# Eight images written out without barriers between them, with the first and last channel product in halves and the weights queued among the last kept groups

**Trace summary.** The page is one execution under the profiler, slowest core; times in us unless marked ns, Lnnn a source line. Parts: engine busy times, 40 slices in busy tenths (PEclk is TensorE's granted clock), DMA queues, the critical chain, the costliest instruction groups (busy, mean ns, idle before and its releaser), DMA issues. The chain is left out here.

```text
span 4050.7 us, 100464 instructions
## 1 busy us (share of the span) xinstructions
PE 3728.0 (92%) x43494; PEld 2640.3 (65%) x43494; DVE 2477.3 (61%) x3895; ACT 1726.2 (43%) x2706; POOL 0.2 (0%) x4
## 2 busy tenths in 40 slices
PE   2699989899898998989898998989989899899989
PEld 1384469745795458944598446974579545894459
DVE  4763587446773487733976358744677348771296
ACT  2550257313672137611575025731367213761156
POOL 0000000000000000000000000000000000000000
PEclk9899999999999999999999999999999999999999
DMA  8976448765587546864388644876558754783334
GB/s 221 284 194 237 178 140 259 244 224 183 155 262 241 197 157 210 266 236 180 129 256 250 239 178 145 258 246 220 186 156 259 244 190 164 209 264 124 135 118 156
DMA packets 522997, 829.81 MB, mean 205 GB/s; under 512 B 31888, under 2 KB 330896, under 8 KB 498960
## 3 DMA queue, kind: packets, MB, share of 16 engines
q1 hardware_dynamic: 519952, 822.82, 62.2%
q10 hardware_dynamic: 2560, 0.08, 0.0%
HBM read 537.58 MB, written 285.21 MB: 203 GB/s over the span
## 5 line engine op out<-in xcount | busy, mean ns | idle before, releaser
L752 PE MATMUL banks<-image,arena 128*128 128x512 f16 x6144 | 1345.3, 382 | 46.0 <-issue 39.0
L752 PEld LDWEIGHTS banks<-image,arena 128*128 128x128 f16 x6144 | 604.6, 99 | 784.9 <-issue 72.7
L886 DVE COPY image<-banks 128x512 f32<-128x512 f32 x128 | 88.5, 692 | 927.1 <-PE banks L752 927.1
L814 PE MATMUL banks<-taps_hi,arena 128*128 128x96 f16 (+2 forms) x9216 | 603.8, 204 | 49.8 <-DVE stage L1007 26.1
L849 ACT ACTIVATE image<-banks 128x512 f32<-128x512 f32 x128 | 76.5, 598 | 1256.2 <-PE banks L752 1256.2
L569 PE MATMUL banks<-dct_scaled,transposed 128*128 128x128 f32 x4096 | 551.2, 279 | 30.5 <-DVE image L608 30.3
L814 PEld LDWEIGHTS banks<-taps_hi,arena 128*128 128x128 f16 x9216 | 533.8, 100 | 57.1 <-issue 49.8
L814 PE MATMUL banks<-taps_lo,arena 128*128 128x96 f16 (+2 forms) x4608 | 551.8, 204 | 0.0
L569 PEld LDWEIGHTS banks<-dct_scaled,transposed 128*128 128x128 f32 x4096 | 506.8, 195 | 32.3 <-issue 32.3
L989 DVE TENSOR_TENSOR arena<-image,arena 128x512 f16<-128x512 f32 x512 | 353.6, 693 | 284.4 <-ACT image L869 284.0
L779 PE MATMUL banks<-transposed,idct_scaled 128*128 128x512 f32 x1024 | 522.2, 594 | 0.0
(11 more groups left out here) (105 smaller groups left out, 4309.9 us busy)
## 6 DMA issues: line engine op xcount, KB each, us to landing
image<-in_x SPq DMA_DIRECT2D x256, 512.0 KB, 6.8
arena<-a_split SPq DMA_DIRECT2D x256, 512.0 KB, 4.2
x_transposed<-transposed SPq DMA_DIRECT2D x512, 256.0 KB, 4.5
out<-stage SPq DMA_DIRECT2D x240, 512.0 KB, 4.5
arena<-x_transposed SPq DMA_DIRECT2D x72, 1024.0 KB, 4.8
stage<-in_x SPq DMA_DIRECT2D x28, 2048.0 KB, 8.2
transposed<-in_x SPq DMA_DIRECT2D x28, 2048.0 KB, 7.8
stage<-x_transposed SPq DMA_DIRECT2D x56, 1024.0 KB, 4.8
```

The costliest lines, as they stand in the source:

```text
L752: last = nc.tensor.matmul(bank, a_ring[:, k % 2, c, w_part, o * P:(o + 1) * P], Z16[:, :, c, x_part, k, :], start=(c == 0 and w_part == 0 ...
L814: nc.tensor.matmul(banks[r][:, at * C:(at + hi - lo) * C], h_ring[:, g % HSLOTS, s, u, at_row:at_row + P], t_part[:, r, lo * C:hi * C], st ...
```

**Timings so far.**

| what | value |
|---|---|
| time, median of 3 runs | 4061.59 us (4053.65 to 4063.03) |
| the profiled execution | 4052.53 us, its span 4050.7 us |
| TensorE busy | 3728.0 us, 92% of the span |
| VectorE busy, ScalarE busy | 2477.3 us (61%), 1726.2 us (43%) |
| granted TensorE clock, mean | 0.966 of full speed |
| DMA | 829.81 MB, 205 GB/s mean |
| weights (`arena<-a_split`), 512 KB each | 4.2 us from issue to landing, median of 256 |
| kept pairs (`x_transposed<-transposed`), 256 KB each | 4.5 us, median of 512 |
| loads for the statistics (`stage<-in_x`, `transposed<-in_x`), 2048 KB each | 8.2 and 7.8 us, medians of 28 |

**Task.**

```python
x: (8, 512, 512, 16)  weight: (512, 512, 16)  filters: (3, 3, 16, 16)  bias: (16,)

def _L0_conv_ref(x, weight):          # M is the 16 x 16 DCT matrix
    Ahat = jnp.einsum('Ddc,kc->Ddk', weight, M)
    Xhat = jnp.einsum('Ndnc,kc->Ndnk', x, M)
    Chat = jnp.einsum('Ddk,Ndnk->NDnk', Ahat, Xhat)
    return jnp.einsum('NDnk,kc->NDnc', Chat, M)

def _L1_conv_ref(x, filters, bias):   # 3 x 3, SAME, NHWC
    out = jax.lax.conv_general_dilated(x, filters, (1, 1), 'SAME',
                                       dimension_numbers=('NHWC', 'HWIO', 'NHWC'))
    return out + bias

x = x + _L0_conv_ref(_gn(x), weight)  # _gn: group norm, 8 groups of 2 channels, per image
x = x + _L1_conv_ref(_gn(x), filters, bias)
```

**Modification.** Semaphores are no longer cleared between images: every wait goes through `reach`, which adds what earlier images have counted (`past`), and the barrier at the end of an image is gone, as is the loop; each of the eight images has its own copy of the code. Where the barrier stood, single waits take its place (output stores and kept pairs before the buffers are loaded again; `c_out` and `f_lo` before the first product). From the second image on the first channel product runs in two halves, groups 0 to 31 after half of the forward groups are complete and groups 32 to 63 after all; the last channel product of every image runs in two halves that lie in banks of their own, each copied when it is done, and the first four backward transposes are issued between the waits for the two. The weights of channel 0 are queued after two of the last five kept pairs, those of channel 1 after two more. The diff below leaves out the places where only `wait_ge` became `reach`.

```diff
@@ -100,8 +100,8 @@
 class Tally:
 
 
-    def __init__(self, sem):
-        self.sem, self.n = sem, 0
+    def __init__(self, sem, before=0):
+        self.sem, self.before, self.n = sem, before, before
 
     def done(self, instruction):
         self.n += 1
@@ -207,6 +207,12 @@
         sem_range = range(min(nums), max(nums) + 1)
         assert len(sem_range) == len(sems)
 
+        past = {s.num: 0 for s in sems}
+
+        def reach(eng, of, n):
+
+            eng.wait_ge(of, past[of.num] + n)
+
         def end_block():
 
             nc.all_engine_barrier(sems_to_clear=sem_range)
...
@@ -672,38 +678,78 @@
             upto = NG if n == STEPS - 1 else min(max(F_EVERY * (n - F_AT + 1), 0), NG)
             return range(min(max(F_EVERY * (n - F_AT), 0), NG), upto)
 
+        Y_ALL = Y_TAPS + 1
+        SLOT_BLOCKS = [len(range(q, NB, QUADS)) for q in range(QUADS)]
+        SLOT_STORES = [len(range(r, STEPS, STAGES)) for r in range(STAGES)]
+
+        def image_done(last):
+
+            def add(n, *of):
+                for one in of:
+                    past[one.num] += n
+            add(C + 1, m_product, m_act, m_dve)
+            add(NG, b_transposed, b_copied, b_product, b_sum, c_norm, c_lo)
+            add(STEPS, c_product, c_out)
+            add(Y_ALL, y_dve)
+            add(3, y_pe)
+            add(1, y_act, x_moved)
+            add(2, pads_zero)
+            for q in range(QUADS):
+                add(RESTAGED * SLOT_BLOCKS[q], restage_in[q])
+            for r in range(STAGES):
+                add(16 * SLOT_STORES[r], stored[r])
+            add(A_LOADED * (C // 2), *a_in)
+            if not last:
+                add(NG, f_transposed, f_product, f_hi, f_lo)
+                add(NG // 2, f_even, f_odd)
+                add(X_LOADED, *x_in)
+                add(16 * UNITS // 2, *stat_loaded)
+                add(X_DONE, x_dve)
+                add(2, x_pe)
+                add(1, x_act)
+                add(KEPT * (NG // XTS), *xt_kept)
+
         LOAD_AT = {min(n for n in range(STEPS) if split_goal(n) >= 8 * (i + 1)): i for i in range(UNITS)}
         STAT_AT = {1 + 3 * i // 2: i for i in range(UNITS)}
 
-        def image(b, following):
+        WHOLE, EARLY, LATE = slice(0, NG), slice(0, NG // 2), slice(NG // 2, NG)
+
+        def image(b, following, first):
 
             with nc.Block() as block:
                 beside = Forward(F_BANKS, 2, True)
 
                 @block.sync
                 def _(sp):
+                    if not first:
+                        for r in range(STAGES):
+                            reach(sp, stored[r], 0)
                     if following is not None:
                         load_unit(sp, x[following], 0)
+                    if not first:
+                        for i in range(XTS // 2):
+                            reach(sp, xt_kept[i], 0)
+                    if following is not None:
                         load_unit(sp, x[following], 1)
                     for k in range(2, C):
-                        sp.wait_ge(m_product, k - 1)
+                        reach(sp, m_product, k - 1)
                         load_a(sp, k)
                         if following is not None and k - 2 in STAT_AT and STAT_AT[k - 2] + 2 < UNITS:
-                            sp.wait_ge(x_dve, GROUPS * (STAT_AT[k - 2] + 1))
+                            reach(sp, x_dve, GROUPS * (STAT_AT[k - 2] + 1))
                             load_unit(sp, x[following], STAT_AT[k - 2] + 2)
                     if following is not None:
-                        sp.wait_ge(x_dve, GROUPS * UNITS)
+                        reach(sp, x_dve, GROUPS * UNITS)
                     restage(sp, 0)
                     restage(sp, 1)
-                    sp.wait_ge(m_product, C)
+                    reach(sp, m_product, C + 1)
                     for j in range(2, NB):
                         if j >= QUADS:
-                            sp.wait_ge(b_sum, GB * (j - QUADS + 1))
+                            reach(sp, b_sum, GB * (j - QUADS + 1))
                         restage(sp, j)
 
                     def store(n, w0, w1):
                         h = n % HALVES
-                        sp.wait_ge(c_out, n + 1)
+                        reach(sp, c_out, n + 1)
                         dst = out[b, 2 * P * h:2 * P * (h + 1), w0:w1, :]\
                             .rearrange("b (i r) w k -> i (b r) (w k)", r=2)
                         src = out_stage[:, n % STAGES, 0:2 * (w1 - w0) * C].rearrange("p (r w) -> p r w", r=2)
@@ -714,7 +760,7 @@
                         for h in range(HALVES):
                             n = HALVES * j + h
                             if following is not None and n in LOAD_AT:
-                                sp.wait_ge(c_lo, 8 * (LOAD_AT[n] + 1))
+                                reach(sp, c_lo, 8 * (LOAD_AT[n] + 1))
                                 load_natural(sp, x[following], LOAD_AT[n], x_in)
                             store(n, w0, w1)
                             if following is not None and n + 1 < STEPS:
@@ -722,43 +768,65 @@
                                     keep(sp, kept)
                                     kept += 1
                     if following is not None:
-                        sp.wait_ge(c_product, STEPS)
-                        load_a(sp, 0)
-                        load_a(sp, 1)
+                        for k in range(2):
+                            for _ in range(2):
+                                keep(sp, kept)
+                                kept += 1
+                            reach(sp, c_product, STEPS)
+                            load_a(sp, k)
                         while kept < NG // 2:
                             keep(sp, kept)
                             kept += 1
-                        all_kept(sp)
-                        for i in range(2):
-                            sp.wait_ge(a_in[i], A_LOADED * (C // 2))
-                    for r in range(STAGES):
-                        sp.wait_ge(stored[r], 16 * len(range(r, STEPS, STAGES)))
-
-                def m_copy(k, o):
-                    src = ps[:, CHUNKS * (k % 2) + o, :].rearrange("p (g u n) -> p g u n", u=2, n=TH)
-                    return Zm[:, :, o // 2, :, o % 2, k, :], src
+                    else:
+                        for r in range(STAGES):
+                            reach(sp, stored[r], 16 * SLOT_STORES[r])
+
+                def m_bank(k, o, part):
+                    if k == C - 1:
+                        at = o % 2 * BANK // 2
+                        return ps[:, CHUNKS + (2 if part == LATE else 0) + o // 2, at:at + BANK // 2]
+                    return ps[:, CHUNKS * (k % 2) + o, part.start * TW:part.stop * TW]
+
+                def m_copy(k, o, part):
+                    src = m_bank(k, o, part).rearrange("p (g u n) -> p g u n", u=2, n=TH)
+                    return Zm[:, part, o // 2, :, o % 2, k, :], src
 
                 @block.tensor
                 def _(pe):
-                    for k in range(C):
-                        if k >= 2:
-                            pe.wait_ge(a_in[k % 2], A_LOADED * (k // 2))
-                            pe.wait_ge(m_act, k - 1)
-                            pe.wait_ge(m_dve, k - 1)
+                    def m_products(k, part):
                         for o in range(CHUNKS):
-                            bank = ps[:, CHUNKS * (k % 2) + o, :].rearrange("p (g n) -> p g n", n=TW)
+                            bank = m_bank(k, o, part).rearrange("p (g n) -> p g n", n=TW)
                             for c in range(CHUNKS):
                                 for w_part, x_part in ((0, 0), (0, 1), (1, 0)):
                                     last = nc.tensor.matmul(bank, a_ring[:, k % 2, c, w_part, o * P:(o + 1) * P],
-                                                            Z16[:, :, c, x_part, k, :],
+                                                            Z16[:, part, c, x_part, k, :],
                                                             start=(c == 0 and w_part == 0 and x_part == 0),
                                                             stop=(c == CHUNKS - 1 and w_part == 1))
-                        last.then_inc(m_product, 1)
+                        return last
+
+                    for k in range(C):
+                        if k >= 2:
+                            reach(pe, a_in[k % 2], A_LOADED * (k // 2))
+                            reach(pe, m_act, k - 1)
+                            reach(pe, m_dve, k - 1)
+                        elif not first:
+                            reach(pe, a_in[k], 0)
+                        if k == 0 and not first:
+                            reach(pe, c_out, 0)
+                            reach(pe, f_lo, -(NG // 2))
+                            m_products(k, EARLY)
+                            reach(pe, f_lo, 0)
+                            m_products(k, LATE).then_inc(m_product, 1)
+                        elif k == C - 1:
```

(113 more changed lines are left out.)

111 lines of the change are left out of this document (56 added, 55 removed).

**Forecast.** TensorE bounds the kernel, so its idle time between stages counts: 71 us idle, 15 us slow clock and 11.8 us waiting for VectorE sum to 98 us; less costs, 92 us off gives 3970 us, between 3950 and 3998.

**Effect.** Change in run time: -2.2%.

| | before | after |
|---|---|---|
| time, median | 4062.14 us (4053.65 to 4063.03) | 3969.81 us (3968.02 to 3972.31) |
| the profiled execution, its span | 4052.53, 4050.7 us | 3970.25, 3968.5 us |
| TensorE busy | 3728.0 us (92%) | 3705.3 us (93%) |
| granted TensorE clock, mean | 0.966 | 0.977 |
| ratio | | 0.9778, 95% interval 0.9761 to 0.9795 |

The kernel became 2.2% faster, 92 us by the medians and 82.2 us by the two profiled spans.

The account below looks back on a forecast made before the run.

Parts of the forecast that it names:

- Forward groups waiting for a late store: Before the forward products: ScalarE, and TensorE with it, waits for stores queued behind the weights; 30.3 us over all passages.
- Standing still until the next channel product: Before the channel products: barrier holds until the last store has landed; about 41 of 46.0 us idle would go.
- follows directly: At passages between images: first channel product directly follows the last forward matmul; part of 71 us of idle time removed.
- Slow clock: After each of seven passages: clock at 0.73 for 9.1 us loses 2.2 us; 15 us removed in all.
- Last copies: Last product in halves: next transposes start while last copies run, removing 11.8 us of waiting for VectorE in eight images.
- Twice as many matmuls: Fifteen split products run twice as many matmuls of 256 columns; weight loads should stay hidden, cost under 3 us.
- the rival by which it takes as long, 4119 us: Split products: 256-column matmul takes 0.216 us like 512, costing 155 us, ending near 4119 us; chance of slower 0.03.

**Why the prediction was right, and where its reasons were not.**

The prediction, 3970 us with 92 us saved, met the measured 3969.81 us. Its method held: take TensorE's idle time at each passage between images, and call it gained where the new order lets TensorE run on. The main cause of the 92 us is that TensorE stands still for less time between images, in two places: while the last forward groups wait for a slot whose store was queued behind 2 MB of weights, and from the last forward matmul to the first channel product of the next image. Together they give 64 of the 82 us between the two spans. The medians' 92 us can be walked in steps, though each median is good to a few us: some 28 come from the loop written out alone (4059.47 to 4031.13 us), some 21 from the waits between images and the second meeting going and from the split products (4031.13 to 4009.95 us; the last product in halves is worth about 9 of them, for with it whole the kernel took 3978.42 us), and about 40 from the new order of the queue (4009.95 to 3969.81 us), which pays only with those waits gone.

- **Forward groups waiting for a late store: 30.3 us predicted, right.** The ten forward groups after the convolution took 128.8 us in seven images and now take 93.3, 35.5 less, the slower clock behind the stop included. With the weights queued first again, and everything else as changed, the kernel took 4009.95 us and these tails 131.1 us.
- **Standing still until the next channel product: 41 us predicted to vanish, because the barrier waits until the last store has landed. This is the step that failed in its reason, and partly in size.** From the start of the last forward matmul to the first channel matmul, 43.9 us in seven passages became 15.6. Of the 28.3 us, 24 were no wait for a store. They were the way back to the start of the loop: with the loop written out and every barrier kept, the passages fell to 20.3 us and the kernel to 4031.13 us. In the trace of before, TensorE's sequencer spends 3.35 to 3.95 us in the branch at each of the six returns and 0.08 us where the loop is left. The last store had landed (by 776.7) about when VectorE ended its last work (776.83), 5 us before TensorE went on. I took the interval from the end of one engine's work to its next as a wait for the DMA, without looking up when that DMA had landed, and I passed over the one passage outside the loop, which showed 3.2 us instead of 6.3 to 7.1. At each return a packet of 16 KB on TensorE's own queue of instructions ended 1.4 to 1.6 us before TensorE went on. The Trainium skill, "Runtime: NRT & Kernel Launch", section "Instruction fetch mechanics", says that a taken branch to code outside the fetched window stops the engine until the target has been fetched; the long branches and these packets agree.
- **What the barrier is worth depends on what comes before it.** In the kernel before it cost at most 4 or 5 us in all beside the loop (20.3 us of passages with barriers, 15.8 without, with the same order of the queue). But with the loop written out and the barriers kept, the new order of the queue gained nothing: 4038.27 us against 4031.13. It took 37.0 us from the forward groups and gave 37.6 us back at the barrier, which now did wait for the last store (issued near 770.3, landed near 776.5, TensorE idle from 769.9 to 777.9). What holds it is SyncE's wait for all landings ahead of the meeting of the engines. Only with that wait gone does the order pay. So order and barrier are one step of about 40 us, and the prediction, which priced them as two terms, had the sum nearly right and the parts wrong.
- **The product "follows directly": wrong.** 1.8 to 2.4 us of idle time stay at each passage, 13.7 us in all. The change took away the meeting of all engines that clears the semaphores, and not the one with which the block of an image ends. There TensorE waits for whoever comes last: in four passages VectorE, whose last result ends 1.36 us after TensorE's last matmul, in three SyncE, which is still issuing the last kept stores; TensorE goes on 0.4 to 0.5 us after the last has come. The weights are not what it waits for: the second load of channel 0 had landed by 768.1, and the product began at 771.1. This meeting also hides most of what splitting the first product could bring, since its first half cannot start before VectorE has ended: with the product whole, three passages took the same 2.1 us, the time was 3975.17 us, and its interval overlaps the change's. A kernel without the meeting was not run.
- **Slow clock: 15 us predicted, nearly right.** The prediction took the slow clock behind one passage, a mean of 0.73 over 9.1 us, for all seven; before, the seven means were 0.71 to 0.81. Now five passages show 1.00 over these 9.1 us, and two still dip, to 0.83 and 0.81. Channel products took 10.4 us less. By an estimate from the lengths of the eight products, that is 16 us of slow clock before, less some 3 us for the two remaining dips and 2.5 us for the doubled number of matmuls. Forward matmuls, busy 551.2 us before, took 542.7.
- **Last copies: 11.8 us predicted.** The traces show 13.9 us. With the last product whole again the kernel took 3978.42 us, 8.6 us more.
- **Twice as many matmuls: under 3 us, right.** A whole image's products take 165.77 us with only the last in halves and 165.66 us with only the first, 165.89 us with both: about 0.1 to 0.2 us for each split product. A matmul of 256 columns takes half the time of one of 512 (84 of them in 9.1 us at full clock against 43), and the rival by which it takes as long, 4119 us, fell with that.
- **Not foreseen: the convolution took 10.5 us longer.** In the trace, TensorE's idle time there that the profile puts down to nothing rose from 15.2 to 26.1 us. In the new kernel 14 of these stops are longer than 0.8 us, and they make up 23.6 us. Each ends 1.3 to 1.5 us after the end of a 16 KB packet on TensorE's own queue of instructions, and from one to the next TensorE runs 256 instructions or a multiple of that, within two. So they look like waits for its own instructions. Why these packets came later than before was not tested. Writing the loop out is not enough for it: with barriers kept and the old order, the convolution took 1458.3 us as in the loop (1458.9). It was 1464.7 us without the waits between images and with the old order. With the barriers and the new order it was 1469.2 us, there mostly by the clock: it stood at half speed for 93.5 us of the convolutions instead of 77.1, while the unexplained stops came to 18.1 us. The cause of the 10.5 us stays open.

The total therefore agreed better than its parts, which is luck in part: the passages and the convolution brought some 23 us less than priced, the tails, last copies and small stages made up part, and the median moved 10 us more than the profiled pair did.

TensorE's unexplained idle time in the convolution, by line: first the kernel before (L560, a forward transpose that runs beside it, L823 and L828), then the kernel after (L884, L893, L898).

```profile
PE banks L560 <- issue: 7.0, 7, 1.1
...
PE banks L823 <- issue: 5.7, 8, 1.3
...
PE banks L828 <- issue: 2.5, 5, 0.8
```

```profile
PE banks L884 <- issue: 11.7, 9, 2.4
PE banks L898 <- issue: 11.0, 8, 2.8
...
PE banks L893 <- issue: 3.4, 4, 1.5
```

Columns: us in total, times, longest.

**What to carry to other kernels.**

Before idle time at a barrier is blamed on a DMA, compare three moments: when the DMA landed, when the last engine ended its work, and when engines went on; what is left behind the later of the first two belongs to the barrier and the branch (5 us here, of which the loop's return was nearly 4). Look in the trace, too, for meetings of the engines that the code does not spell out: here the end of a block is one, and it stayed when the barrier was taken away. Look for an instance of the same passage outside the loop: it prices the loop for nothing. And price an earlier finish only together with the wait that comes next, since a reordering that gains 37 us in front of a barrier can be paid back there to the last microsecond.

**What the runs showed of the hardware.**

- The return to the start of a loop whose body is one image's code (about 12,400 instructions of all engines) cost TensorE 3.3 to 4.4 us each time. Nearly all of it is the branch of its sequencer, 3.35 to 3.95 us when it returns and 0.08 us when it leaves the loop.
- Two meetings of all engines with the semaphores cleared between them took 1.0 to 1.3 us from the last engine's coming to TensorE's next matmul (loop written out, barriers kept); one meeting alone took 0.4 to 0.5 us (the kernel after).
- TensorE's unexplained stops in the convolution look like waits for instructions. In the kernel after, one began at 582.0 and one at 587.7, 256 instructions of TensorE apart; packets of 16 KB of instructions ended at 581.8 and 588.6, and TensorE went on at 583.3 and 590.1, 1.5 us later each time. 352 such packets stand against some 90,200 instructions of TensorE, 256 for each. The Trainium skill, "Runtime: NRT & Kernel Launch", section "Instruction fetch mechanics", gives blocks of 16 KiB or 256 instructions; the packets' size and the distance of the stops agree. Its view that crossing a block is mostly hidden holds for most crossings here, and not for these 14 stops; around the first two the DMA engines were busy 94 to 114% by the profile's share. No run changed the fetch or the DMA traffic beside it, so what makes it late is not shown.
- Two stores of 256 KB each landed 3.2 us after their issue behind nothing but other stores (the kernel before), and 5.6 to 6.2 us after it behind two loads of 512 KB (loop written out, barriers kept, new order).
